# Sixteen key norms as c'Gc, eight of them multiplied and summed in one VectorE instruction each, with the steps of the loop in a new order

## The edit

All four chunks are now G chunks of two matmuls, so a tile has eight matmuls in place of nine, and preparation makes four chunks of G in place of three. Chunks 0 and 2 go to bank 0: VectorE multiplies each in one instruction and ScalarE sums the products, four instructions with an accumulator for each chunk. Chunks 1 and 3 go to bank 1: VectorE runs one `tensor_tensor_reduce` for each head, 128 columns multiplied and summed at once, eight for each tile. The squares from PSUM and the 1024-element reduction are gone. The denominators of a half batch are one matmul of the four-byte sum before, and two matmuls of a rounded high part (ScalarE) and the rest (GpSimd) after. The steps of all engines are in a new order with other distances between the stages, semaphores are split by bank, and the load of W_qkv moves behind the loop into another buffer.

```diff
--- before.py
+++ after.py
@@ -65,15 +65,16 @@
 CT_SLOT = ring(TP, CT_SLOTS, 4)
 PROB_SLOTS = 4
 PROB_SLOT = ring(TP, PROB_SLOTS, 3)
-GRAM = 1
-GRAMS = KC - GRAM
+ADDED = (0, 2)
 
 
 PIECES = [slice(NT * n // 4, NT * (n + 1) // 4) for n in range(4)]
 
 
-HIGH_AT, LOW_AT, TWICE_AT = (4, 6, 11, 13), (5, 7, 12, 14), (6, 11, 13, 15)
-QUERY_HIGH_AT, QUERY_LOW_AT = (2, 8), (3, 9)
+HIGH_AT, LOW_AT, TWICE_AT = (5, 7, 10, 14), (6, 8, 11, 15), (6, 10, 14, 16)
+QUERY_HIGH_AT, QUERY_LOW_AT = (3, 8), (4, 9)
+SUM_HIGH_AT, SUM_LOW_AT, SUMMED_AT = (-1, 0), (-1, 0), (0, 3)
+LOG_AT, INVERSE_AT, NEWTON_AT, FULL_AT, NORM_AT = (1, 4), (2, 5), (2, 5), (3, 6), (5, 7)
 
 
 def before(slot, t):
@@ -186,7 +187,7 @@
...
         def gram_at(n):
 
-            return [q for q in range(GRAM, KC) if n == 8 + 4 * (q - GRAM)]
+            return [q for q in range(KC) if n == 4 + 4 * q]
 
         def turn_bank(j):
...
         def steps(i, last):
 
             for t in range(LAG, TP if last else TP + LAG):
-                yield tuple(u if not last or u < TP else None for u in (t, t + 2, t + 3, t + 4, t + 5))
+                yield tuple(u if not last or u < TP else None for u in range(t, t + 5))
 
...
+        def sums_at(w, table):
+
+            for half, n in enumerate(table):
+                if w is not None and w % NT == n % NT and w >= n % NT + (NT if n >= 0 else 0):
+                    yield (w // NT if n < 0 else w // NT - 1), half
 
...
 
@@ -796,31 +797,31 @@
                 slot = CT_SLOT[k % TP]
                 if c == 0:
                     pe.wait_ge(S.ctl, done(i, k, 1))
-                t, before_c = (k, c - 2) if c >= 2 else (k - 1, KC + c - 2)
-                if before_c < GRAM:
-                    pe.wait_ge(S.ksq, done(i, t, GRAM, before_c + 1))
-                else:
-                    pe.wait_ge(S.kprod, done(i, t, GRAMS, before_c - GRAM + 1))
+                    pe.wait_ge(S.p2, done(i, k - 1, 1))
+                if c == 1:
+                    pe.wait_ge(S.p3, done(i, k - 1, 1))
+                if c == 2:
+                    pe.wait_ge(S.p0, done(i, k, 1))
+                if c == 3:
+                    pe.wait_ge(S.p1, done(i, k, 1))
                 cols = slice(c * BANK, (c + 1) * BANK)
-                terms = ((cTh, T.wkh), (cTh, T.wkl), (cTl, T.wkh)) if c < GRAM else ((cTh, T.wkh), (cTh, T.wkl))
-                for n, (x, w) in enumerate(terms):
-                    last = nc.tensor.matmul(psK[0:ROWS, c % 2, :], x[:, slot, :], w[:, cols], start=(n == 0), stop=(n == len(terms) - 1))
-                last.then_inc(S.kmm, 1)
+                nc.tensor.matmul(psK[0:ROWS, c % 2, :], cTh[:, slot, :], T.wkh[:, cols], start=True, stop=False)
+                nc.tensor.matmul(psK[0:ROWS, c % 2, :], cTh[:, slot, :], T.wkl[:, cols], start=False, stop=True).then_inc((S.k0, S.k1, S.k2, S.k3)[c], 1)
 
             def score_half(i, s, half):
                 slot, b = CT_SLOT[s % TP], s % TP // NT
-                if s % NT == 0 and half == 0:
+                if s % NT == 0 and half == 1:
                     pe.wait_ge(S.qh, batch_done(i, s // NT, 2))
                     pe.wait_ge(S.ql, batch_done(i, s // NT, 2))
-                pe.wait_ge(S.zz, done(i, s, 2, half - 1))
+                pe.wait_ge((S.z0, S.z1)[half], done(i, s - 1, 1))
                 cols = slice(half * BANK, (half + 1) * BANK)
                 for n, (x, w) in enumerate(((cTh, qwh), (cTh, qwl), (cTl, qwh))):
                     last = nc.tensor.matmul(psS[0:ROWS, half, :], x[:, slot, :], w[:, b, cols], start=(n == 0), stop=(n == 2))
-                last.then_inc(S.smm, 1)
+                last.then_inc((S.s0, S.s1)[half], 1)
...
             def denominators(i, batch, half):
 
-                if half == 0:
-                    pe.wait_ge(S.acc, done(i, NT * (batch + 1) - 1, 1))
+                pe.wait_ge(S.accl, batch_done(i, batch, 2, half + 1))
+                if batch == 0:
+                    pe.wait_ge(W.unit, 1)
                 if den_bank(i, batch, half) is psM_all:
                     pe.wait_ge(S.dneg, batch_done(i, batch, 2, half))
-                nc.tensor.matmul(den_bank(i, batch, half), T.ones[0:ROWS, :], acc[:, batch % 2, half * BANK:(half + 1) * BANK],
-                                 start=True, stop=True).then_inc(S.den, 1)
-
-            def step(i, v, s, r, k, x):
-                if k is not None:
-                    key_chunk(i, k, 0)
-                if s is not None:
-                    score_half(i, s, 0)
+                cols = slice(half * BANK, (half + 1) * BANK)
+                nc.tensor.matmul(den_bank(i, batch, half), unit[0:ROWS, :], sum_high[0:ROWS, cols], start=True, stop=False)
+                nc.tensor.matmul(den_bank(i, batch, half), unit[0:ROWS, :], turned_low[0:ROWS, batch % 2, cols],
+                                 start=False, stop=True).then_inc(S.den, 1)
+
+            def step(i, w, e, s, k, x):
                 if x is not None:
                     if x % NT == 0:
                         pair, b = x // TP, x % TP // NT
@@ -849,24 +849,24 @@
                     pe.wait_ge(S.ctl, done(i, x - 1, 1))
                     nc.tensor.transpose(psT[:, 0:ROWS], raw[:, x % TP // NT, x % NT, :],
                                         T.ident[0:ROWS, 0:ROWS]).then_inc(S.ct, 1)
...
+                if w is not None:
+                    weigh_half(i, w, 1)
+                    weigh_half(i, w, 0)
                 if k is not None:
-                    key_chunk(i, k, 1)
-                if v is not None:
-                    weigh_half(i, v, 0)
-                if k is not None:
-                    key_chunk(i, k, 2)
+                    key_chunk(i, k, 3)
                 if s is not None:
                     score_half(i, s, 1)
-                if k is not None:
-                    key_chunk(i, k, 3)
-                if v is not None:
-                    weigh_half(i, v, 1)
-                if v is not None:
-                    if v % NT == NT - 1:
-                        denominators(i, v // NT, 0)
-                    elif v % NT == 3 and v > NT:
-                        denominators(i, v // NT - 1, 1)
-                l = late(i, v)
+                if x is not None:
+                    key_chunk(i, x, 0)
+                if s is not None:
+                    score_half(i, s, 0)
+                if x is not None:
+                    key_chunk(i, x, 1)
+                for batch, half in sums_at(w, SUMMED_AT):
+                    denominators(i, batch, half)
+                if x is not None:
+                    key_chunk(i, x, 2)
+                l = late(i, w)
...
+            def product_sums(i, k, c):
+                act.wait_ge((S.p0, S.p2)[c // 2], done(i, k, 1))
+                act.wait_ge(R.x, done(i, k - 2, 1))
+                act.wait_ge((S.a2, S.a0)[c // 2], done(i, k - 1 + c // 2, 1))
                 for j in range(HB):
                     h = HB * c + j
-                    last = nc.scalar.activation(unused[:, c, j, :], psK[0:ROWS, c % 2, j * D:(j + 1) * D], ACT.Square,
+                    last = nc.scalar.activation(unused[:, j, :], prod[:, k % 2, c // 2, j * CD:(j + 1) * CD], ACT.Copy,
                                                 accum_out=ss[:, k % 2, 0, h:h + 1])
-                last.then_inc(S.ksq, 1)
-
-            def product_sums(i, k):
-                act.wait_ge(S.kprod, done(i, k, GRAMS, 1))
-                for j in range(HB):
-                    h = HB * GRAM + j
-                    last = nc.scalar.activation(unused[:, 1, j, :], prod[:, k % 2, 0, j * CD:(j + 1) * CD], ACT.Copy,
-                                                accum_out=ss[:, k % 2, 0, h:h + 1])
-                last.then_inc(S.kadd, 1)
-
-            def exponentials(i, s):
-                act.wait_ge(S.zz, done(i, s, 2))
-                nc.scalar.activation(prob[:, probs(s), :], prob[:, probs(s), :], ACT.Exp, bias=T.shift[0:ROWS, :]).then_inc(S.expd, 1)
+                last.then_inc((S.a0, S.a2)[c // 2], 1)
+
+            def exponentials(i, e):
+                act.wait_ge(S.z1, done(i, e, 1))
+                act.wait_ge(S.z0, done(i, e, 1))
+                nc.scalar.activation(prob[:, probs(e), :], prob[:, probs(e), :], ACT.Exp, bias=T.shift[0:ROWS, :]).then_inc(S.expd, 1)
+
+            def sum_high_half(i, batch, half):
+                cols = slice(half * BANK, (half + 1) * BANK)
+                act.wait_ge(S.acc, done(i, NT * (batch + 1) - 1, 1))
+                act.wait_ge(S.den, batch_done(i, batch - 1, 2))
+                nc.scalar.activation(sum_high[0:ROWS, cols], acc[:, batch % 2, cols], ACT.Copy).then_inc(S.acch, 1)
...
-            def step(i, v, s, r, k, x):
-
-                e = s - 1 if s is not None and s > 0 else TP - 1 if s is None and v == TP - 2 else None
+            def step(i, w, e, s, k, x):
+                for batch, half in sums_at(w, SUM_HIGH_AT):
+                    sum_high_half(i, batch, half)
+                if late(i, w) == 3:
```

(175 more changed lines are left out.)

102 lines of the change are left out of this document (44 added, 58 removed).

## The program it belongs to

```python
q = (layernorm(x) @ Wq).reshape(B, Sq, H, D)
k = (ctx @ Wk).reshape(B, Skv, H, D)
v = (ctx @ Wv).reshape(B, Skv, H, D)
q = rmsnorm(q, gq); k = rmsnorm(k, gk)     # x * rsqrt(mean(x^2) + eps) * g, per head
scores = jnp.einsum('bqhd,bkhd->bhqk', q, k) * scale
attn = jax.nn.softmax(scores, axis=-1)
out = jnp.einsum('bhqk,bkhd->bqhd', attn, v).reshape(B, Sq, H * D)
x = x + out @ Wo
# then self attention with 8-bit rounding, and a gated shared-key attention, each with a residual
```

## Baseline

| | before |
|---|---|
| measured, median of 3 | 1530.04 us |
| the profiled execution's own time | 1526.53 us |
| its span | 1524.8 us |
| TensorE matmul busy | 1438.0 us, 94% |
| VectorE busy | 1300.6 us, 85% |
| ScalarE busy | 1156.1 us, 76% |
| GpSimd busy | 942.6 us, 62% |
| mean granted TensorE clock | 0.982 of full speed |

### One profiled run, no edit

One profiled execution on the slowest core, in us unless ns is written; L12 is line 12 of the kernel. 1 busy time (PEld: TensorE's weight loads), 2 busy tenths in 40 slices (PEclk: granted clock), 3 DMA queues, 4 the chain that ended last, 5 costly groups with the idle time before them and its releaser, 6 DMA issues. The chain is left out here.

```text
span 1524.8 us, 29153 instructions
## 1 busy us (share of the span) xinstructions
PE 1438.0 (94%) x6176; PEld 973.3 (64%) x6176; DVE 1300.6 (85%) x2093; ACT 1156.1 (76%) x4810; POOL 942.6 (62%) x1474
## 2 busy tenths in 40 slices
PE   5996999999999999999999999999999999976886
PEld 3664666666666666666666666666666666853554
DVE  6876888998988898889888998988998988765985
ACT  5886888787888887788878787887878877534763
POOL 4001778887878887788878787878887876010000
PEclk9998999999999999999999999999999999996998
DMA  3000000000000000000000000000001011000000
GB/s 139 37 1 1 1 1 23 7 17 17 8 22 2 23 1 22 2 22 1 22 2 22 10 13 21 3 22 2 23 1 47 1 49 42 1 1 0 8 7 15
DMA packets 9818, 25.05 MB, mean 16 GB/s; under 512 B 736, under 2 KB 6016, under 8 KB 9520
## 3 DMA queue, kind: packets, MB, share of 16 engines
q1 hardware_dynamic: 9648, 23.49, 4.3%
HBM read 22.44 MB, written 1.05 MB: 15 GB/s over the span
## 5 line engine op out<-in xcount | busy, mean ns | idle before, releaser
L807 PE MATMUL psK<-wkh,c_cTh 128*124 128x512 f32 x832 | 509.2, 612 | 6.1 <-DVE c_prod L1235 2.8
L1235 DVE TENSOR_TENSOR c_prod<-psK,c_c 124x512 f32<-124x512 f32 x624 | 427.0, 684 | 65.6 <-PE psK L807 61.7
L1529 POOL TENSOR_TENSOR c_acc<-c_acc,c_prob 123x1024 f32<-123x1024 f32 (+1 forms) x192 | 459.1, 2391 | 2.6 <-issue 1.4
L827 PE MATMUL psO<-c_prob,raw 123*128 123x512 f32 (+1 forms) x832 | 424.9, 591 | 0.0
L1021 ACT ACTIVATE c_unused<-c_prod 124x128 f32<-124x128 f32 x832 | 247.5, 299 | 110.5 <-DVE c_prod L1235 110.5
L1252 DVE TENSOR_TENSOR c_prob<-psS,c_ss 124x512 f32<-124x512 f32 x416 | 286.9, 690 | 50.2 <-PE psS L818 34.8
L807 PE MATMUL psK<-wkl,c_cTh 128*124 128x512 f32 x832 | 328.6, 395 | 0.0
L1027 ACT ACTIVATE c_prob<-c_prob,shift 124x1024 f32<-124x1024 f32 x208 | 238.9, 1149 | 56.7 <-DVE c_prob L1252 45.4
L1242 DVE TENSOR_REDUCE c_ss<-c_prod 124x8 f32<-124x1024 f32 x208 | 253.8, 1220 | 7.2
L1013 ACT ACTIVATE c_unused<-psK 124x128 f32<-124x128 f32 x832 | 218.8, 277 | 52.9 <-PE psK L807 37.4
L807 PEld LDWEIGHTS psK<-wkh,c_cTh 128*124 128x124 f32 x832 | 154.4, 186 | 143.6 <-issue 88.7
(11 more groups left out here) (312 smaller groups left out, 2311.5 us busy)
## 6 DMA issues: line engine op xcount, KB each, us to landing
raw<-in_ctx SPq DMA_DIRECT2D x16, 799.5 KB
raw<-in_L_xattn_Wq SPq DMA_DIRECT2D x3, 512.0 KB, 9.7
xs<-in_x SPq DMA_DIRECT2D x1, 1024.0 KB, 5.7
big<-in_L_xattn_Wk SPq DMA_DIRECT2D x1, 1024.0 KB, 9.0
c_prod<-in_L_xattn_Wo SPq DMA_DIRECT2D x1, 1024.0 KB, 5.2
out<-s_y SPq DMA_DIRECT2D x8, 128.0 KB, 1.7
big<-in_L_ffn_W_qkv SPq DMA_DIRECT2D x1, 768.0 KB, 12.9
c_wqkv<-in_L_attn_W_qkv SPq DMA_DIRECT2D x1, 768.0 KB, 15.9
```

What stands on the lines that cost most here:

```text
L807: last = nc.tensor.matmul(psK[0:ROWS, c % 2, :], x[:, slot, :], w[:, cols], start=(n == 0), stop=(n == len(terms) - 1))
L827: nc.tensor.matmul(psO[:, half, :], raw[0:rows, b, tile, :], prob[0:rows, probs(v), half * BANK:(half + 1) * BANK], start=(tile == 0), sto ...
L1235: nc.vector.tensor_tensor(prod[:, k % 2, c - GRAM, :].rearrange("p (h c) -> p h c", c=CD), psK[0:ROWS, c % 2, :].rearrange("p (h c) -> p h ...
L1529: nc.gpsimd.tensor_tensor(acc[0:rows, batch % 2, :], acc[0:rows, batch % 2, :], prob[0:rows, probs(s), :], ALU.add).then_inc(S.acc, 1)
```

## Expected

The prediction took TensorE and VectorE, drawn level, to bound the loop: 5.27 us a tile in place of 5.45, 0.18 us saved over 208 tiles, 38 us, giving 1492 us. The range was 1464 to 1562 us.

## Measured

Faster: a run takes 3.1% less time than it did.

The kernel after takes 1480.52 us (median of four runs, 1480.01 to 1483.34) where the kernel before takes 1529.38 us (1528.43 to 1530.05), measured beside it. The ratio is 0.9688, with a 95% interval from 0.9674 to 0.9702: 48.9 us less by the medians.

A forecast was written before the change was run, and what follows sets the result against it.

The forecast's parts named there:

- the direction and the range: Whole kernel: faster by over 0.2% with chance 0.7, within 0.2% 0.05, slower 0.25; range 1464 to 1562 us.
- TensorE has no slack, and a matmul a tile is worth 48 us: Loop: TensorE busy 299.2 of 300 us; one matmul less could take a tile from 5.45 to 5.22 us, 48 us.
- VectorE draws level with TensorE, at 0.27 to 0.29 us for each multiply-and-sum: Loop: VectorE loses a product and the reduction, gains eight multiply-and-sums, and comes to 5.1 to 5.3 us a tile.
- 5.27 us a tile follows from 5.1 to 5.3 us of VectorE: Loop: TensorE and VectorE sometimes wait for each other over two banks; 5.27 us a tile, 38 us saved, 1492 us.
- The strongest way to the other side: VectorE's sums: accumulator reading does not overlap, about 0.34 us each, 5.7 us a tile, about 1582 us; slower has chance 0.25.
- The cheaper denominators "take off a little more": TensorE in the loop: cheaper denominators save a little beyond the removed matmul; no size given, left out of the sum.
- The fourth chunk of G "adds a little": The added chunk of G, made in preparation, costs a little time; no size given, left out of the sum.

## Review

### Why the direction and the range were right, and where the reckoning failed

The main cause of the gain is the matmul that is no longer there. TensorE sets the length of every tile. Putting one matmul of 512 columns a tile back into the kernel after took it from 1480.5 to 1525.0 us; taking that matmul alone out of the kernel before, with everything else as it was, took it from 1527.9 us, measured beside it, to 1482.8. The change as a whole gives 1480.5. The eight multiply-and-sums, the lost reduction, the cheaper denominators and the new order together are worth about 3 us of the 49 (ratios of 0.9706 and 0.9688), and the intervals of the two ratios overlap.

**TensorE has no slack, and a matmul a tile is worth 48 us.** Right, and it is the main part of the result. The distance of two such matmuls, 0.23 us, times 208 tiles is 48 us. An undisturbed tile went from 5.31 to 5.07 us (the mean of some 150), the loop's mean from 5.44 to 5.20. That the whole change gives 49 us, so close to this one term, is partly luck: other terms nearly cancel. By the traces before and after the cheaper denominators take off about 12 us more, but an odd tile of 5.5 us in 14 batches gives back about 7, the first six tiles of the loop 2, the later start of the loop 3.6, and the six tiles at the loop's branches, 6.2 to 6.4 us in both kernels, gain nothing from the matmul.

**VectorE draws level with TensorE, at 0.27 to 0.29 us for each multiply-and-sum.** This is the step that failed. The price was taken from the duration of a plain instruction (0.276 us for 124 columns) and from ScalarE's summing pairs. The trace after has one start every 0.21 us. The duration of one includes an end that overlaps the next, and the accumulator's reading of 83 ns lies wholly under the next instruction. The trace before had the better guide: of VectorE's 512-column instructions one starts 0.60 us behind the other, as these lines of its timeline show, and 384 columns less at 1.05 ns (684 less 276 ns, over 388 columns) leave 0.20 us.

```profile
807.61 0.68 DVE L1235 TENSOR_TENSOR c_prod<-psK,c_c 124x512 f32<-124x512 f32 x1
808.21 0.28 DVE L1269 TENSOR_TENSOR c_cTl<-psT,c_cTh 128x124 fp32r<-128x124 f32 x1
```

Eight cost 1.7 us a tile in place of the 2.2 to 2.3 taken, so VectorE stands at 4.71 us and not at 5.1 to 5.3. For this the forecast left the loop at 5.27 us a tile where 5.20 was measured, and at 1492 us it is 11.5 us too high. That VectorE no longer matters at 4.71 us was shown by summing half the width: a tenth less VectorE work in the loop, 1479.2 us, no change. The Trainium skill says, in "VectorE: DVE Perf Modes", section "Two Vector instructions with no wait between them", that an instruction that also writes out its accumulator is two instructions, the main one and a read; the trace agrees, with its pair of 285 and 83 ns.

**5.27 us a tile follows from 5.1 to 5.3 us of VectorE.** The kernel after never came there, so this step was not put to the test by it. A kernel with two multiply-and-sums more in each tile came close: between two branches of the loop VectorE was busy 5.04 us a tile, 97% of the time, and the tile's mean was 5.22 us in place of 5.18. So next to a nearly full VectorE TensorE lost 0.04 us a tile, with both engines handing two banks back and forth. That kernel as a whole took 1512.2 us, 32 us more, and most of this is another thing: each of the six tiles at the loop's branches took 9.4 to 10.3 us in place of 6.2 to 6.4, because VectorE stood there a second time for 1.5 to 1.9 us, TensorE waited 2.5 to 3.0 us for it, and behind one of these waits the granted clock was 0.50 for 2.7 us. The prediction has no such term, and what the second stop waits for stays open. What VectorE at 5.1 to 5.3 us would have cost is not known from these runs.

**The strongest way to the other side**, 0.34 us for each sum and 1582 us, did not come: the reading of the accumulator overlaps. With two sums more in each tile, 0.43 us of VectorE work, the kernel still stayed below the time before, at 1512.2 us.

**The cheaper denominators "take off a little more".** Left out of the sum, and not small in TensorE's work: one denominator costs TensorE 0.86 us before and 0.47 after, which is 12 us over the kernel. With the four-byte form put back the kernel took 1487.7 us, 5 to 7 us more; in the traces of the two kernels the loop is 10.6 us longer. The new order costs something on the other side: in 14 of 16 batches the last Newton instruction of VectorE runs while GpSimd adds over the context, takes 1.18 to 1.29 us in place of 0.69, and makes a key matmul of TensorE late; that tile takes 5.5 us in place of 5.07. With the Newton instruction one step later the kernel took 1476.5 us, 4 us less. The Trainium skill has a rule for this in "SBUF — State Buffer", section "Who interferes with whom": a VectorE instruction with two inputs in SBUF contends with a GpSimd instruction that reads SBUF, and the later one is blocked. The trace agrees: GpSimd's addition started first, at 604.81 us, and ended at 605.82; VectorE's, from 605.07, ended at 606.36, 0.54 us after it, and the other 13 ended 0.54 to 0.56 us after theirs.

**The fourth chunk of G "adds a little".** Right: the loop begins at 142.7 us where it began at 139.1 us, 3.6 us later in the two traces.

### What to carry to other kernels

When one engine is full in every slice of a loop, count what leaves that engine, by the distance between the starts of its instructions, and take the sum at face value where the next engine keeps below the new tile: here VectorE at 92% of the time left TensorE full, and at 97% it cost 0.04 us a tile. Then look at the tiles one by one and not at their mean: a loss of 32 us that looked like two engines in each other's way lay for the most part in six tiles at the branch of the loop. Price a train of short VectorE instructions by the distance of their starts and not by their duration; where the trace has only single ones, the distance of two longer ones less the difference in width is the better guide. When the order of a loop changes, look for the odd tile: the new order brought an overlap of VectorE and GpSimd in SBUF that the old one did not have, and it was on the path.

### What the runs showed of the hardware

- A VectorE multiply-and-sum over 128 four-byte columns, one input in PSUM and one in SBUF, starts every 0.21 us in a train of four; durations are 285 ns for it and 83 ns for the read of the accumulator. At 64 columns the duration is 219 ns.
- A VectorE instruction over 512 columns with both inputs in SBUF takes 0.69 us by itself and 1.18 to 1.29 us when it starts 0.26 to 0.38 us behind a GpSimd addition over SBUF of 1.0 us; moved apart, all 32 take 680 to 704 ns.
- Two engines that exchange two banks, VectorE busy 5.04 us a tile and TensorE 99.8% of the time, run at 5.22 us a tile between two branches of the loop, against 5.18 us with VectorE at 4.71 us.
- At each of the loop's six branches in the kernel after VectorE stands 1.7 to 1.9 us and the tile takes 6.2 to 6.4 us in place of 5.07. With two more summing instructions a tile VectorE stands a second time there, 1.5 to 1.9 us, and the tile takes 9.4 to 10.3 us. At one of these branches the granted clock was 0.50 from 630.5 to 633.2 us, the level of 1.2 GHz, after TensorE had stood idle for 2.8 us.
